# Attention in a decoder block: other slots for the row-max tiles and the weighing, and another bank order in the last two heads' scores

**Profile.** The page is one execution under the profiler, slowest core; times in us unless marked ns, Lnnn a source line. Parts: engine busy times, 40 slices in busy tenths (PEclk is TensorE's granted clock), DMA queues, the critical chain, the costliest instruction groups (busy, mean ns, idle before and its releaser), DMA issues.

```text
span 986.7 us, 20078 instructions
## 1 busy us (share of the span) xinstructions
PE 958.7 (97%) x7632; PEld 599.0 (61%) x7632; DVE 742.7 (75%) x1175; ACT 639.8 (65%) x1371; POOL 257.2 (26%) x451
## 2 busy tenths in 40 slices
PE   4999999999999999999999999999999999999998
PEld 3876665445545555445443764444444699999997
DVE  7579779999999999999923787888887844455542
ACT  4653357777778787777777324888888644444543
POOL 6522123333222223232244210111114312222210
PEclk9999999999999999999999998999999999999999
DMA  6996762232323131313525887334441111122001
GB/s 210 316 352 230 247 195 90 80 99 68 110 67 109 56 100 59 102 52 104 173 90 169 270 318 234 99 124 145 139 130 36 64 55 54 65 65 64 23 21 43
DMA packets 78272, 124.01 MB, mean 126 GB/s; under 512 B 10624, under 2 KB 51872, under 8 KB 73120
## 3 DMA queue, kind: packets, MB, share of 16 engines
q1 hardware_dynamic: 78176, 122.73, 38.1%
HBM read 72.48 MB, written 49.17 MB: 123 GB/s over the span
## 4 chain that ended last, share of the span: by engine, by line
PE 89%; DVE 7%; ACT 1%; DMA 1%; SPq 1%; issue 1%; POOL 0%; ACTq 0%; DVEq 0%
PE bank L862 20%; PE bank L841 17%; PE bank L717 12%; PE bank L698 10%; PE bank L699 9%; PE bank L700 9%; DVE mx L1222 6%; PE bank L896 3%; PE bank L690 3%; PE bank L725 2%; PE bank L685 2%; DMA xt<-in_x_dram 1%; PE bank L738 1%; ACT probs L1115 1%; DVE probs L1215 1%
## 5 line engine op out<-in xcount | busy, mean ns | idle before, releaser
L1115 ACT ACTIVATE probs<-bank 128x512 f32<-128x512 f32 (+3 forms) x1024 | 456.8, 520 | 113.7 <-PE bank L841 107.1
L1222 DVE TENSOR_REDUCE mx<-bank 128x2 f32<-128x1024 f32 (+5 forms) x416 | 435.6, 1084 | 32.8 <-PE bank L717 19.9
L841 PE MATMUL bank<-q_st,k_st 64*128 64x512 f32 (+3 forms) x1024 | 265.9, 425 | 4.8 <-ACT probs L1115 3.5
L862 PE MATMUL bank<-probs,nx_mem 128*32 128x512 f32 (+3 forms) x2048 | 230.8, 528 | 0.4 <-POOL probs L1583 0.4
L841 PEld LDWEIGHTS bank<-q_st,k_st 64*128 64x128 f32 x1024 | 131.4, 186 | 154.4 <-ACT probs L1115 138.8
L717 PE MATMUL bank<-k_st,q_st 62*128 62x154 f32 (+4 forms) x1280 | 217.8, 352 | 4.8 <-DVE mx L1222 2.1
L717 PEld LDWEIGHTS bank<-k_st,q_st 62*128 62x128 f32 x1280 | 131.0, 188 | 71.9 <-DVE mx L1222 54.9
L1583 POOL TENSOR_SCALAR_AFFINE_SELECT probs<-probs 128x256 f32<-128x256 f32 x256 | 103.7, 409 | 198.4 <-ACT probs L1115 196.2
L1592 POOL TENSOR_TENSOR oN<-oT,rs 128x256 f32<-128x256 f32 x64 | 40.6, 635 | 212.8 <-DVE rs L1326 212.8
L1153 ACT ACTIVATE hT<-bank,b_sb 128x512 f32<-128x512 f32 x64 | 44.2, 690 | 72.7 <-PE bank L700 72.7
L1474 DVE TENSOR_TENSOR hT_lo<-hT,hT_hi 128x512 fp32r<-128x512 f32 x64 | 42.7, 687 | 54.5 <-ACT hT_hi L1156 53.5
(11 more groups left out here) (126 smaller groups left out, 1263.7 us busy)
## 6 DMA issues: line engine op xcount, KB each, us to landing
q_st<-q_parts SPq DMA_DIRECT2D x48, 256.0 KB
q_st<-qx_parts SPq DMA_DIRECT2D x48, 256.0 KB
xt<-in_x_dram SPq DMA_DIRECT2D x16, 512.0 KB, 5.9
q_parts<-probs SPq DMA_DIRECT2D x16, 512.0 KB, 4.4
k_parts<-probs SPq DMA_DIRECT2D x16, 512.0 KB, 3.9
k_st<-k_parts SPq DMA_DIRECT2D x32, 256.0 KB
qx_parts<-probs SPq DMA_DIRECT2D x16, 512.0 KB, 4.8
v_aug<-vst_mem SPq DMA_DIRECT2D x8, 544.0 KB, 4.4
```

The lines of the kernel that those rows point to most:

```text
L841: pe.matmul(bank[:, score_bank(a, use), 0:n], keys_of(a, v0)[rows, i // 2, P * kb:P * kb + P], q_st[w][rows, i // 2, lo:lo + n], start=Tru ...
L862: last = pe.matmul(bank[32 * i:32 * i + 32, acc_bank(a, v0, hf), lo - HF * hf:lo - HF * hf + n], v_cur[w // 2][:, col:col + 32], probs[:, ...
L1115: act.activation(probs[:, use % NPT, 0:n], bank[:, score_bank(a, use), 0:n], ACT.Exp, scale=SCALE).then_inc(a.exp_done, 1)
L1222: dve.tensor_reduce(mx[:, par, part].rearrange("p (j y) -> p j y", j=2)[:, :, blocks.start:blocks[-1] + 1:blocks.step], banks[:, :, 0:len( ...
```

**Old kernel.**

- median of three runs: 990.29 us
- profiled execution, own time: 988.45 us
- its span: 986.7 us
- PE busy: 958.7 us (97%)
- DVE busy: 742.7 us (75%)
- ACT busy: 639.8 us (65%)
- chain that ended last: PE 89%, DVE 7%, ACT 1%
- granted TensorE clock: 0.995

**Computes.**

```python
nx = _ln(x, ln1_scale, ln1_bias)
qkv = nx @ W_qkv
q, k, v = (_heads(qkv[..., i * D_MODEL:(i + 1) * D_MODEL], B, L) for i in range(3))
ctx = _attend(q, k, v, causal)                 # softmax(q k^T / 4) v, causal
x = x + merge_heads(ctx) @ W_self_out
nx = _ln(x, ln2_scale, ln2_bias)
q = _heads(nx @ W_q, B, L)
kv = encoder_output @ W_kv
ctx = _attend(q, k, v, None)                   # 154 keys, no mask
x = x + merge_heads(ctx) @ W_cross_out
nx = _ln(x, ln3_scale, ln3_bias)
ffn = jax.nn.relu(nx @ W1 + b1) @ W2 + b2
return x + ffn
```

**Patch.** Eleven of the 20 max tiles of SA get another place in the window, and four weighings go one score earlier in their step. In the last two groups the first score goes to a bank of the max tiles instead of the fourth, and the waits on `exp_done` and `m_free` follow the new order of banks. The first transposes of stage E go one step earlier in XA, and the first feature product waits for one more exponential.

```diff
         SA = Attention("S", True, L, L // P, q_parts, k_parts, v_aug, self_ctx, [0, 1, 2], [3], [(4, 5), (6, 7)],
-                       units_at=(1, 7, 7, 13, 13, 18, 22, 24, 29, 30, 34, 34, 37, 40, 43, 43, 46, 49, 53, 53), turn_at=2,
-                       weigh_at=(4, 0, 1, 1, 3, 2, 2, 2, 1, 1, 0, 2),
+                       units_at=(1, 7, 7, 13, 13, 17, 21, 23, 28, 30, 34, 34, 38, 38, 44, 45, 47, 49, 52, 54), turn_at=2,
+                       weigh_at=(4, 0, 1, 1, 2, 1, 1, 1, 1, 1, 0, 2),
                        sums_at=(8, 1), invert_at=(10, 3), back_at=(14, 14), divide_at=(5, 4))
@@ score_bank
             if at < 0:
                 return a.s_banks[use % a.SB]
             x, y = a.m_banks[1]
-            return [*(a.s_banks[(use - at + c) % a.SB] for c in range(a.SB)), y, x][at % END_RING[a]]
+            return [y, *(a.s_banks[(use - at + c) % a.SB] for c in range(a.SB)), x][at % END_RING[a]]
@@ score_free
             at = use - 4 * a.NS * (4 * B - 2)
-            return a.SB + use + 1 - (a.SB if at < a.SB else min(at + 1, END_RING[a]))
+            return a.SB + use + 1 - (a.SB if at < 0 else 4 if at < 5 else END_RING[a])
@@ scores (TensorE)
-                    if use == 4 * a.NS * (4 * B - 2) + a.SB:
+                    if use == 4 * a.NS * (4 * B - 2):
                         pe.wait_ge(a.m_free, (a.MT + 1) * 4 * B - 1)
                     if a is SA and use == 4 * a.NS * (4 * B - 2) + 4:
                         pe.wait_ge(a.m_free, (a.MT + 1) * 4 * B)
@@ ahead_e (TensorE)
-                if step == 5:
+                if step == 4:
                     transposes(E, 0, 0, 2)
                 if step == 8:
-                    pe.wait_ge(XA.exp_done, XA.SB + 4 * 4 * B * XA.NS - 3)
+                    pe.wait_ge(XA.exp_done, XA.SB + 4 * 4 * B * XA.NS - 2)
                     pe.wait_ge(w_low, 2)
                     pe.wait_ge(nxT_low, 2)
                     features_e(0, 0, 0)
```

**Outcome.** Run time went up by 0.58%.

The changed kernel takes 996.71 us (median, 994.43 to 999.2) against 991.33 us in the same comparison. The ratio is 1.0058, with a 95% interval of 1.0038 to 1.0079: 3.8 to 7.8 us slower. The profiled executions differ by a little more, a span of 993.9 us against 986.7 us.

The account below looks back on a forecast made before the run. VectorE's row maxima (24.18 of 25.60 us per window) and gapless TensorE were taken as near their limit; 990.3 - 3.5 (windows) - 0.6 (tails) + 0.8 (transposes) = 987.0 us, range 980 to 994.

Parts of the forecast that it names:

- the 1.42 us that VectorE idles is the ceiling of a gain: Regular causal-attention windows: VectorE idles 1.42 us of 25.60, 20 us over 14, the most that moving tiles and weighings can return.
- Some 9 us of short waits for max tiles can be reached by new places: Causal-attention windows: 7.4 + 4.1 - 2.6 = 8.9 us of short waits; 40% returns, 0.25 us per window, 3.5 us in all.
- An earlier weighing may fill time in which TensorE stands for exponentials: Causal-attention windows: weighing one score earlier in four steps may fill TensorE's stands between two scores; no size of its own.
- Strongest way to the other side: Window end: tiles 12, 14, 15, 16, 19 come later, VectorE starves, 0.4 us more per window, 996 us; no own chance given.
- The new bank order gains 0.3 us at each tail: Last two head groups of each attention: fourth score bank from the first score on gains 0.3 us per tail, 0.6 together.
- The transposes one step earlier make TensorE stand 0.8 us for the normalization: End of cross attention: TensorE stands about 0.8 us for the normalization, ScalarE runs dry; a cost of 0.8 us.

**Why the prediction was wrong.**

The kernel got 5.4 us slower by the medians (991.33 to 996.71 us; the ratio of 1.0058 is 5.7 us) where 987.0 us and a small gain were forecast, and the time lies above the range of 980 to 994 us.

**The main cause: in each of the 14 regular windows of the causal attention TensorE, which works in program order, now stands for ScalarE to free a score bank, and all work behind it comes about a quarter of a microsecond late.** The 14 windows took 362.25 us instead of 358.27, 3.98 us more, 0.28 each. Of these, 0.38 us come with the new banks alone, the rest with the new places. In one window read closely: with the weighing of step 7 (the product of values and probabilities) one score earlier, the second score of that step is issued behind the weighing, a piece of 1.07 us, and starts 14.99 us into the window instead of 13.67. Its exponential ends at 16.12 instead of 15.24. The first score of step 8 needs its bank and starts 0.05 us after that, in each of the 14 windows; in the kernel before it started 0.77 us after the end of that exponential, so that it had nothing to wait for there. The weighing of step 8 follows at 16.60 us instead of 16.33, though that of step 7 had started 0.11 us early. The stretch between the two weighings takes 2.6 us in all five kernels whose weighings of steps 5 to 7 are moved, and 2.23 to 2.25 us in the three others. No run put the weighing of step 7 back alone, so its share against those of steps 5 and 6 is read from the traces only.

The two halves of the change each lose, and partly mend each other: with the four weighings moved alone the windows took 367.06 us, 8.79 more, with the max tiles moved alone 364.39 us, 6.12 more. The last loss lies ahead of the weighing of step 6, which starts at 11.78 us instead of 11.50; it was not taken apart further. Moving only three weighings, with that of step 4 left where it was, took 361.17 us. VectorE shows the delay as longer waits for max tiles: its idle time in the windows rose from 21.5 to 28.1 us.

The steps of the prediction:

- *VectorE, at 24.18 of 25.60 us, and TensorE limit the window; the 1.42 us that VectorE idles is the ceiling of a gain.* As a ceiling it was never put to the test, since no variant's windows came under 358.27 us. But it leaves out ScalarE, which is busy only 20.34 us of the window and yet holds TensorE up, because a score can start only when the exponential three scores back has freed its bank. A share of busy time does not show this.
- *Some 9 us of short waits for max tiles can be reached by new places; 40% of them, 3.5 us, will be.* This is the step that failed. The waits for tiles did not shrink, they grew: counted in the same way, without the one long wait of 2.6 us, from 8.9 to 17.3 us, and in a window from 0.22 and 0.27 us to 0.22, 0.47 and 0.39 us. The 40% rested on no row. A list of waits says what the present order loses, not what another order will; with both engines at their limit a moved piece delays everything behind it on TensorE, and where VectorE had almost no gap before (six reductions in 6.60 us), it had no slack either.
- *An earlier weighing may fill time in which TensorE stands for exponentials.* Wrong in sign. It cost 0.63 us a window alone. It puts a score more behind the weighing, so that score's exponential is late, and TensorE stands for exponentials more and not less.
- *Strongest way to the other side: tiles 12, 14, 15, 16 and 19 come later and starve VectorE near the end of the window, 996 us.* The time was hit by luck. It was to come from the windows alone, 0.4 us in each or 5.6 us; they lost 0.28 us each, 3.98 us, and the rest of the difference lies elsewhere. VectorE does starve there, but these tiles are the smaller reason: with max tiles 14 to 16 back at their places only 1.10 of the 3.98 us returned (the windows took 361.15 us), with tiles 12 and 13 back nothing (362.33 us).
- *The new bank order gains 0.3 us at each tail.* Wrong. The last two groups of the causal attention took 48.07 us instead of 47.73, and 48.10 with the new banks and the old places. The wait of the first score for the last maximum was weighed too lightly: TensorE stood 0.57 us ahead of that score, which started 0.14 us after the last reduction had ended. ScalarE had its work later by that, and the second weighing of the stretch started 2.12 us into it instead of 1.77, a delay that stayed to its end. The last regular window, in which that stand lies, also took 0.18 us more with the new banks alone (25.70 us instead of 25.52). In the cross attention the window in which the new order begins took 10.69 us instead of 10.62.
- *The transposes one step earlier make TensorE stand 0.8 us for the normalization, and ScalarE runs dry.* Right, with the cost counted too low. TensorE stood 0.79 us for the normalization, and ScalarE waited 1.78 us for the scores behind the transposes instead of 1.13. The end of the cross attention with what follows took 236.07 us instead of 234.92, 1.15 us more where 0.8 had been counted.

So of the 7.2 us between the profiled executions 4.0 come from the windows, 1.2 from the transposes, 0.3 from the banks. The other 1.7 us lie mostly in the first two windows of the cross attention (1.50 us), in a stretch that the change does not touch and that varies by itself.

TensorE's share of busy time hides all this. It was busy 356.30 us in the windows before and 360.26 after, for the same matmuls: the stands are booked as work, because a matmul that follows closely is shown as one run with the one ahead. The Trainium skill says in Perfetto Trace Analysis, section "Tensor Engine Instruction (MATMUL, LD_WEIGHTS)", that the ends of TensorE's instructions are estimated from their size, not observed. The rows agree: TensorE's busy time is no measure of its work here. The starts of its instructions are of more use, set beside the ends of what they need.

The Trainium skill says in TensorE: Matmul & The Clock Gate, section "Step-by-step: what each phase is for", that only weight loads are pulled ahead and matmuls keep their program order. The traces agree: with all four weighings moved alone, the max tile that came to stand behind the weighing of step 4 started 8.04 us into the window instead of 7.22, not ahead of it or beside it.

**What to carry to other kernels.**

Where two engines are both near their limit in a steady window, take the list of waits as a price list only for removing a wait, not for moving work; look for what each moved piece now stands ahead of. Place work for the engine that starves (here a max tile for VectorE or a score for ScalarE) ahead of a long piece that nobody waits for yet. With few buffers in turn, ask also who needs the buffer back: a late score here held up a later one through its bank. When taking one stand away returns nothing (tiles 12 and 13 apart again left the windows at 362.33 us), look for another wait that ends at the same time. Places found together belong together: the halves of this change lost 8.8 and 6.1 us apart and 4.0 us together, so half of such a set should not be taken over or judged alone.

**What the runs showed of the hardware.**

The second window of the cross attention follows one in which TensorE has stands of up to 0.8 us for ScalarE and 0.5 us for VectorE (it is busy 10.61 of 11.90 us there before the change). The second window's length goes with TensorE's granted clock, which is a mix of its two levels of 1.2 and 2.4 GHz there. Between variants that do not differ at that place it was 11.12 us at a mean of 0.85 of full clock (four weighings moved alone), 12.12 at 0.72 (the kernel before) and 15.25 at 0.59, the last in the kernel with three weighings moved:

```profile
609.38:624.63 15.25, 14.64 (x75) 6.47 (x73) 7.71 (x11) 8.30 (x16) 0.62 (x1) 0.59 0.49 149
```

That one window can hide or feign 3 to 4 us, about as much as the effect under study. The same holds for the end of the causal attention, where with the old banks it was 47.73 us at a mean clock of 0.96 and 46.74 us in the kernel with the weighings alone, where the clock stayed at full:

```profile
503.93:550.67 46.74, 46.44 (x336) 19.09 (x336) 13.09 (x36) 37.94 (x96) 21.56 (x52) 1.00 0.42 137
```

With the new banks it was 47.12 us at full clock, in the kernel with tiles 12 and 13 back:

```profile
498.82:545.94 47.12, 46.82 (x337) 19.20 (x335) 13.09 (x36) 38.18 (x96) 21.36 (x52) 1.00 0.42 136
```

So the new banks cost 0.34 to 0.38 us at either clock, and the stretch of lower clock about 1 us. Cutting the traces at equal events and comparing stretch by stretch kept these apart from the change.

Unexpected too: with the new places of the tiles VectorE's busy time in the 14 windows was 2.2 to 2.6 us lower (334.2 to 334.4 against 336.7 us) for the same 389 instructions, in all four kernels that had them and in none that had not. It is not less work. The records of reductions that run closely overlap: one lasts 1.22 us, and the next starts 1.13 to 1.14 us after it. Where the next starts up to 0.09 us late, no gap is shown, and the stand counts as busy. Summed record by record VectorE's time is 356.1 us before and 355.2 us after, and the overlap of neighbours grew from 19.9 to 21.5 us; together that is the 2.5 us. So short stands hid in the busy time before, and the growth of the idle time, 6.5 us, overstates what the windows lost, 3.98 us.
